# Gated attention in chunks of 464 columns, with both halves of the value product behind the last chunk

### Which function is being tuned?

```python
# b = 2, n = 48 * 48 = 2304, NUM_HEADS = 12, HEAD_DIM = 32, GP_NUM = 20
attn = jax.nn.softmax(jnp.einsum('bhnd,bhmd->bhnm', q, k) * scale, axis=-1)
gp = gp_w.reshape(NUM_HEADS, GP_NUM, HEAD_DIM)
t = jax.nn.softplus(t_param)[0]
gw = jax.nn.softmax(jnp.einsum('bhnd,hmd->bhnm', q, gp) / t, axis=-1)
group_weight = jnp.einsum('bhnm,bhkm->bhnk', gw, gw)
attn = attn * group_weight
attn = attn / (attn.sum(axis=2, keepdims=True) + 1e-08)
out = jnp.einsum('bhnm,bhmd->bhnd', attn, v)
```

### What was edited?

The chunk width of the gated attention goes from 384 to 464 columns, so that a tile has five chunks (four of 464 and one of 448) instead of six. As five is odd, banks alternate over the two tiles of a pair. The buffers of `e` go from 4 to 5. Both halves of the value product come behind the last chunk, where before one half stood in each of the last two.

```diff
-    SW = 384
-    NC = L // SW
+    SW = 464
+    chunks = spans(L, SW)
+    NC = len(chunks)
...
-    EB = 4
+    EB = NC
...
-        def bank(first, c):
-            return ps[:, first[c % len(first)], 0:SW]
+        def bank(first, k, c):
+
+            return ps[:, first[(NC * k + c) % len(first)], 0:chunks[c][1]]
+
+        def part(c):
+            return slice(chunks[c][0], chunks[c][0] + chunks[c][1])
...
-                                     ops[rhs][0:rows, buf, c * SW:(c + 1) * SW], start=start, stop=stop)
+                                     ops[rhs][0:rows, buf, part(c)], start=start, stop=stop)
...
                             if not b:
                                 continue
-                            if c >= NC - NO and not first:
-                                if opening and c == NC - NO:
+                            if c == NC - 1 and not first:
+                                if opening:
 
                                     pe.wait_ge(s_output_taken, b.n + 1)
-                                values(b, tb + (k - 1), 1 - k, c - (NC - NO), start=opening)
+                                for o in range(NO):
+                                    values(b, tb + (k - 1), 1 - k, o, start=opening)
...
-                                act.activation(e[:, (NC * k + c) % EB, :], bank(SCORE_B, c), ACT.Exp).then_inc(s_keys_exped, 1)
+                                act.activation(e[:, (NC * k + c) % EB, 0:chunks[c][1]], bank(SCORE_B, k, c), ACT.Exp).then_inc(s_keys_exped, 1)
...
-                                act.activation(junk[:, c % NA, :], bank(SCORE_A, c), ACT.Exp,
+                                act.activation(junk[:, (NC * k + c) % NA, 0:chunks[c][1]], bank(SCORE_A, k, c), ACT.Exp,
                                                bias=nmax[:, ta + k, c:c + 1],
                                                accum_out=zsum[:, ta + k, c:c + 1]).then_inc(s_exped, 1)
...
-                    dve.scalar_tensor_tensor(w[:, k, c * SW:(c + 1) * SW], bank(GATE, c), 1.0,
-                                             e[:, (NC * k + c) % EB, :], ALU.mult, ALU.mult,
+                    dve.scalar_tensor_tensor(w[:, k, part(c)], bank(GATE, k, c), 1.0,
+                                             e[:, (NC * k + c) % EB, 0:chunks[c][1]], ALU.mult, ALU.mult,
                                              accum_out=dpart[:, k, c:c + 1]).then_inc(s_weighted, 1)
...
-                                dve.tensor_reduce(nmax[:, ta + k, c:c + 1], bank(SCORE_A, c), AX.X, ALU.max,
+                                dve.tensor_reduce(nmax[:, ta + k, c:c + 1], bank(SCORE_A, k, c), AX.X, ALU.max,
                                                   negate=True).then_inc(s_max_taken, 1)
```

More of the change, by code:

```diff
@@ L2188, in begin, with score, keys, weights @@
                         pe.sem_inc(s_begun, 1)
-                def score(h, t, c):
+                def score(h, t, k_, c):
                     pe.wait_ge(s_exped, CHUNKS * h.n + NC * t + (c + 1))
                     for n, (q, k, rows) in enumerate(score_sets):
-                        last = product(bank(SCORE_A, c), q, k, rows, h.buf, t, c, n == 0, n == len(score_sets) - 1)
+                        last = product(bank(SCORE_A, k_, c), q, k, rows, h.buf, t, c, n == 0, n == len(score_sets) - 1)
                     last.then_inc(s_scored, 1)
-                def keys(h, t, c):
+                def keys(h, t, k_, c):
                     pe.wait_ge(s_keys_exped, CHUNKS * h.n + NC * t + (c + 1))
                     for n, (q, k, rows) in enumerate(score_sets):
-                        last = product(bank(SCORE_B, c), k, q, rows + (3 if n == 0 else 0), h.buf, t, c, n == 0,
+                        last = product(bank(SCORE_B, k_, c), k, q, rows + (3 if n == 0 else 0), h.buf, t, c, n == 0,
                                        n == len(score_sets) - 1)
                     last.then_inc(s_keys_scored, 1)
-                def weights(h, t, c):
+                def weights(h, t, k, c):
                     pe.wait_ge(s_weighted, CHUNKS * h.n + NC * t + (c + 5 - len(GATE)))
-                    product(bank(GATE, c), gate[1], gate[0], gate[2], h.buf, t, c, True, True).then_inc(s_gate, 1)
+                    product(bank(GATE, k, c), gate[1], gate[0], gate[2], h.buf, t, c, True, True).then_inc(s_gate, 1)
                 def values(h, t, k, o, start=False, stop=False):
@@ L2227, in pair @@
                             if b:
-                                keys(b, tb + k, c)
+                                keys(b, tb + k, k, c)
                             if a:
-                                score(a, ta + k, c)
+                                score(a, ta + k, k, c)
                             if b and c:
-                                weights(b, tb + k, c - 1)
+                                weights(b, tb + k, k, c - 1)
                             elif b and not first:
-                                weights(b, tb + (k - 1), NC - 1)
+                                weights(b, tb + (k - 1), 1 - k, NC - 1)
                             if not b:
                                 continue
-                            if c >= NC - NO and not first:
-                                if opening and c == NC - NO:
+                            if c == NC - 1 and not first:
+                                if opening:
                                     pe.wait_ge(s_output_taken, b.n + 1)
-                                values(b, tb + (k - 1), 1 - k, c - (NC - NO), start=opening)
+                                for o in range(NO):
+                                    values(b, tb + (k - 1), 1 - k, o, start=opening)
                 def turn(one, h):
@@ L2252, in flush @@
                 def flush(two):
-                    weights(two, QT - 1, NC - 1)
+                    weights(two, QT - 1, 1, NC - 1)
                     for o in range(NO):
```

### What did one profiled run look like?

The page is one execution under the profiler, slowest core; times in us unless marked ns, Lnnn a source line. Parts: engine busy times, 40 slices in busy tenths (PEclk is TensorE's granted clock), DMA queues, the critical chain, the costliest instruction groups (busy, mean ns, idle before and its releaser), DMA issues. The chain is left out here.

```text
span 9940.6 us, 159486 instructions
## 1 busy us (share of the span) xinstructions
PE 7787.8 (78%) x42468; PEld 3591.0 (36%) x42468; DVE 6985.3 (70%) x15202; ACT 4769.7 (48%) x10416; POOL 1693.3 (17%) x1484
## 2 busy tenths in 40 slices
PE   4956777776674899999999999944565599999994
PEld 2422333333341333333333333322344344444442
DVE  4869999994344788888888888749632366666662
ACT  0273333332223788888888888710137322222230
POOL 0006777772220000000000000012134100000000
PEclk9969999998875899999999999977775699999996
DMA  4147666663352010011110111041442434434425
GB/s 160 46 173 204 195 193 195 193 182 113 159 166 79 15 29 24 21 29 29 29 29 16 28 29 29 3 185 39 177 150 56 91 74 83 83 76 87 87 47 175
DMA packets 427120, 939.21 MB, mean 94 GB/s; under 512 B 140029, under 2 KB 263861, under 8 KB 397688
## 3 DMA queue, kind: packets, MB, share of 16 engines
q1 hardware_dynamic: 421400, 925.71, 32.7%
q10 hardware_dynamic: 5184, 7.08, 0.2%
HBM read 679.86 MB, written 252.72 MB: 94 GB/s over the span
## 5 line engine op out<-in xcount | busy, mean ns | idle before, releaser
L2350 DVE TENSOR_REDUCE at_nmax<-at_ps 128x384 f32 (+1 forms) x2592 | 1438.1, 555 | 495.0 <-PE at_ps L2180 479.9
L2281 ACT ACTIVATE at_junk<-at_ps,at_nmax 128x384 bf16<-128x384 f32 x2592 | 1508.1, 582 | 499.4 <-DVE at_nmax L2350 467.2
L2326 DVE SCALAR_TENSOR_TENSOR at_w<-at_ps,at_e 128x384 f32<-128x384 f32 x2592 | 1418.1, 548 | 35.6 <-PE at_ps L2180 29.7
L2278 ACT ACTIVATE at_e<-at_ps 128x384 f32<-128x384 f32 x2592 | 1252.7, 483 | 130.8 <-PE at_ps L2180 127.9
L2708 ACT ACTIVATE at_w<-at_ps 128x768 f32<-128x768 f32 x648 | 524.9, 810 | 1344.3 <-PE at_ps L2637 1344.2
L2180 PE MATMUL at_ps<-at_ka,at_qa 96*128 96x384 bf16 x2592 | 889.3, 343 | 231.6 <-ACT at_junk L2281 146.1
L799 POOL TENSOR_TENSOR ss_read<-ss_state,ss_cb 128x768 f32<-128x768 f32 x576 | 1042.2, 1809 | 147.3 <-DVE ss_state L926 110.0
L2745 DVE TENSOR_REDUCE at_nmax<-at_ps 128x1 f32<-128x384 f32 x1296 | 681.3, 553 | 401.0 <-PE at_ps L2611 341.6
L871 ACT ACTIVATE ss_ps<-ss_dt,ss_a_rate 128x768 f32<-128x768 f32 x576 | 521.3, 905 | 916.7 <-DVE ss_state L926 912.0
L2180 PE MATMUL at_ps<-at_qa,at_ka 99*128 99x384 bf16 x2592 | 863.9, 333 | 84.1 <-ACT at_e L2278 58.4
L2180 PE MATMUL at_ps<-at_kb,at_qb 96*128 96x384 bf16 x2592 | 881.1, 340 | 0.0
(11 more groups left out here) (214 smaller groups left out, 12023.6 us busy)
## 6 DMA issues: line engine op xcount, KB each, us to landing
ss_cb<-c_rows SPq DMA_DIRECT2D x1152, 192.0 KB, 3.5
split<-ps_p SPq DMA_DIRECT2D x72, 576.0 KB, 6.1
gn_x<-x SPq DMA_DIRECT2D x12, 2304.0 KB, 19.0
plain<-ps_y SPq DMA_DIRECT2D x24, 1152.0 KB, 4.2
at_rel<-rel_h SPq DMA_DIRECT2D x108, 216.0 KB
xn<-gn_x SPq DMA_DIRECT2D x9, 2304.0 KB, 9.6
at_xs<-split SPq DMA_DIRECT2D x36, 576.0 KB
at_xs<-split SPq DMA_DIRECT2D x36, 432.0 KB
```

Source lines behind the costliest of these rows:

```text
L2278: act.activation(e[:, (NC * k + c) % EB, :], bank(SCORE_B, c), ACT.Exp).then_inc(s_keys_exped, 1)
L2281: act.activation(junk[:, c % NA, :], bank(SCORE_A, c), ACT.Exp, bias=nmax[:, ta + k, c:c + 1], accum_out=zsum[:, ta + k, c:c + 1]).then_in ...
L2326: dve.scalar_tensor_tensor(w[:, k, c * SW:(c + 1) * SW], bank(GATE, c), 1.0, e[:, (NC * k + c) % EB, :], ALU.mult, ALU.mult, accum_out=dpa ...
L2350: dve.tensor_reduce(nmax[:, ta + k, c:c + 1], bank(SCORE_A, c), AX.X, ALU.max, negate=True).then_inc(s_max_taken, 1)
```

### How long did it take before?

| what | before |
|---|---|
| median of 3 runs | 9940.93 us (9935.53 to 9943.99) |
| the profiled execution | span 9940.6 us |
| in 5400 to 5700 us: TensorE matmul busy | 274.63 us of 300 |
| the same stretch: VectorE busy | 251.16 us |
| the same stretch: ScalarE busy | 250.55 us |
| the same stretch: granted TensorE clock | 0.99 |

### What was predicted before the run?

No single engine bounds throughout: TensorE sets value chunks, VectorE the others. Plain chunks 4.82 us plus a fifth of 2.2 to 2.3 save 50 to 95 us over 432 tiles, less some 10 for breaks: 9872 us, range 9825 to 9925.

### Faster or slower?

New time over old: 0.9782, so faster.

| what | before | after |
|---|---|---|
| median | 9938.23 us (9931.79 to 9943.99, 4 runs) | 9723.01 us (9713.73 to 9727.72, 4 runs) |
| ratio | | 0.9782, 95% interval 0.9766 to 0.9799 |
| span of the profiled execution | 9940.6 us | 9712.0 us |

What follows compares the result with a forecast made beforehand.

Steps and rivals of the forecast that it cites:

- In the value chunks VectorE waits for TensorE, in the others it runs back to back: Gated attention before the change: two chunks with value products 1.52 and 1.54 us apart, the other four 4.18 us together.
- The four plain chunks grow from 4.18 to 4.82 us: Chunks without value products: two VectorE passes over 77 more columns on average add 0.16 us to each of four.
- slope of 1.03 ns a column and pass: VectorE passes: 0.55 us on 384 elements, 0.949 us on 768, so about 1.03 ns an element and 0.15 us fixed.
- Both halves together cost 1.2 to 1.3 us of TensorE instead of 1.44: Merged value product behind the last chunk: one wait for the array to empty goes, 1.2 to 1.3 us instead of 1.44.
- The fifth chunk is set by TensorE and takes 2.2 to 2.3 us: Last chunk of a tile: five products of 461 columns, 0.98 us, plus both value product halves, 2.2 to 2.3 us.
- The breaks in each head may give back some 10 us: Sums, turn and flush in each head restart a chain of longer chunks, which may lose some 10 us of the gain.
- The way to end slower: Merged burst saves no drain (1.44 us), plain chunks lengthen by 0.2 us each: 7.40 us a tile, 10010 us; chance of slower 0.07.
- forecast 7.07 us a tile (the middle): Tile of the gated attention: 7.02 to 7.12 us after the change, 0.12 to 0.22 us less than 7.24.

### Why was the prediction wrong: right direction, a third of the size?

**The main cause.** The kernel went from 9938 to 9723 us because each tile of the gated attention lost a whole chunk on VectorE, and the chunk with the value products did not grow with the width. The two parts of the change can be told apart:

- With both halves of the value product joined and the width left at 384, the kernel took 9901.12 us: 34 us less, 0.05 us a tile (7.24 to 7.19).
- From there to the changed kernel, that is, by the width of 464, it was another 178 us, 0.42 us a tile (7.19 to 6.77). A chunk of 0.98 us goes; four others grow by 0.15, 0.07, 0.16 and 0.16 us; the burst's chunk stays where it was, 2.03 and 2.04 us.
- With width 464 and the halves left apart the kernel took 10191.7 us, since the first half then stands at the chunk in which VectorE is only just writing the scaled values: TensorE waited 0.87 us a tile. With the scaled values written one chunk earlier and the halves still apart it took 9799.12 us, 138 us less than the kernel before the change. So what joining the halves is worth depends on the rest: 34 us at width 384, 76 us at width 464 against the kernel with the values scaled earlier, and 469 us where the first half has to wait for them.

**"In the value chunks VectorE waits for TensorE, in the others it runs back to back": right, with one exception.** The distance of 1.13 us at chunk 1 was not VectorE's own. Each of the two PSUM banks for pass A's scores makes a round trip every two chunks: 0.70 us from VectorE's maximum to ScalarE's Exp, 0.73 to TensorE's next product, 0.63 to 0.65 to the next maximum, 2.06 to 2.08 us in all. In the rolled loop (10 of a head's 18 tiles) at width 384 the two chunks 0 and 1 took 0.95 + 1.13 = 2.08 us, just this. In straight-line copies of the loop body, where the round trip takes 0.59, 0.73 and 0.52 us, chunk 1 took 1.02 us. At width 464 VectorE's own pace is the limit there, so this chunk grew by 0.07 us only.

**"The four plain chunks grow from 4.18 to 4.82 us": mis-sized.** They grew to 4.72 us, and the 0.10 us too much is the exception just told: chunk 1 grew by 0.07 instead of 0.16 us, the other three by 0.15, 0.16 and 0.16. The forecast's slope of 1.03 ns a column and pass was right. The distance at chunk 0 rose from 0.95 to 1.10 us for 80 more columns in the maximum and 64 in the multiplication (448 columns, as it is that of the tile's last chunk), 1.04 ns. By the same numbers a chunk has about 0.15 us on VectorE that do not depend on its width.

**"Both halves together cost 1.2 to 1.3 us of TensorE instead of 1.44": right.** From gate product to next key product it is 1.40 us, 1.20 more than the 0.20 us of a plain product. The Trainium skill, page "TensorE: Matmul & The Clock Gate", section "Step-by-step: what each phase is for", says that the drain of one matmul normally overlaps the fill of the next. The trace agrees for the plain products, which are 0.36 us long and start 0.20 us apart; at the switch to the value product's 32-column tiles 0.29 us passed.

**"The fifth chunk is set by TensorE and takes 2.2 to 2.3 us": this step failed, and it is the largest.** TensorE's cycle over that chunk is 2.19 us, at the low end of the forecast, but VectorE's distance from maximum to maximum is 2.04 us, and the tile follows VectorE's distances. TensorE had come to the burst with a lead. The forecast put this overlap at nothing. The lead is what two chunks on VectorE take beyond the round trip of a bank: in the changed kernel 2.43 less 2.29 us (0.79, 0.80 and 0.70 us) makes 0.14 us, and 0.14 us was measured as the distance by which the maximum ahead of the burst stands further behind its score product than the one after it; ahead of the first burst of the kernel before it was 1.01 + 1.09 less about 2.06, or 0.04 us, and 0.04 us was measured; with the halves joined at width 384, 0.01 us was measured. Moving the three small scaling operations out of the two chunks ahead of the burst removed the lead, and the burst's chunk went from 2.04 to 2.19 us; that run shows the cause in the distances, while its total (9990 us) is dominated by the stretched chunk 1. From width 384 to 464 the two chunks ahead of the burst grew from 2.07 us (1.09 and 0.98, halves joined) to 2.43, the round trip only from about 2.06 to 2.29. So the lead grew, and it ate the 0.16 us by which the five products grew.

**"The breaks in each head may give back some 10 us": wrong in sign.** The mean distance from head to head fell by 8.95 us. Ten tiles in the rolled loop give 4.7 us of it. The remaining eight tiles and the breaks gave 4.3 us; the straight-line tiles fell from 6.90 to 6.53 us, about 3 us for eight, so the breaks gained about 1.3 us a head rather than losing.

**The way to end slower** (a burst of both halves that saves no drain and stretches the plain chunks) did not occur: 6.77 us a tile, not 7.40. The real danger was another, that the wide chunks without the joined halves are 257 us slower.

Of the forecast 7.07 us a tile (the middle), 0.2 us too much came from the burst's chunk and 0.1 us from the plain ones. That 0.30 us holds for the 240 rolled tiles, 72 us. The other 192 gained 0.37 us each instead of 0.17, 38 us, and the breaks gained some 31 us instead of losing 10. By this estimate that is all of the 149 us by which the forecast missed.

The Trainium skill, page "VectorE: DVE Perf Modes", section "Rules for kernel authors", tells to keep the number of VectorE operations small rather than that of semaphores. Fewer passes over the same columns did pay here, 432 of each of two kinds less. The section "The DRAIN you can't avoid" of the Trainium skill's page "VectorE: DVE Perf Modes" reports that a semaphore behind each of eight copies cost nothing extra. No run here compares the same operations with and without one. What the runs show is another cost: the three small scaling operations, each of which waits for the one before, made their chunk some 0.94 us longer when they stood in a row, and add 0.10, 0.07 and 0.15 us when each stands in a chunk of its own.

### What carries over to other kernels?

Where a pipeline alternates between a stretch paced by one engine and a burst on another, a burst costs its own cycle less the lead that its engine has gained. In these runs the lead was the slow engine's time for as many chunks as there are buffers, less the buffer's round trip. Widening the chunks removed fixed costs and raised the lead at once. Before a chunk count is changed, look at which chunk each small dependent step lands on: here one half of the value product stood a chunk too early for its operand, and a gain of 138 us became a loss of 257.

### What did the runs show of the hardware that was not expected?

- The same code is slower in a rolled loop. From a score product to VectorE's maximum on it the kernel before took 0.63 us in the rolled loop and 0.52 us in straight-line copies; a tile took 7.24 and 6.90 us, after the change 6.77 and 6.53. It is the inner loop over tiles alone: the straight-line tiles of heads 2 to 22 stand in the outer loop over heads, where the values that they wait for depend on its index, and those of the last head stand in no loop; both took 0.52 and 6.90 us. What in the inner loop causes it was not tried.
- Taking the value products out lowers TensorE's clock: the granted clock over 5100 to 5700 us fell from 0.99 to 0.93 at width 464. The Trainium skill, page "TensorE: Matmul & The Clock Gate", section "What's actually happening", names two states of this clock, 1.2 and 2.4 GHz; the windows at 0.50 and 1.00 agree. Leaving work out is thus no clean measure of what the work costs.
- In the kernels without value products, every second rolled tile was longer, by about 0.3 us at width 384 and 0.4 us at width 464 (5.86 and 6.25 us; the loop's body holds two tiles). In the kernel before and in the changed one they were alike to 0.01 us. What in the loop's turn takes this time was not isolated.
